# Taking 3 of 16 gathers of a turn off GpSimd: rows picked by one-hot matmuls in the second edge pass of a graph network kernel

## The chip, the cores and the metric

One NeuronCore of a Trainium2 chip. The metric is the device time of one execution in microseconds (us), the median of several. TensorE is PE in the rows, its weight loads PEld, VectorE DVE, ScalarE ACT, GpSimd POOL and SyncE SP.

## The reference

Four graph layers over 3125 nodes of 128 features and 100000 edges, sorted by destination. Behind each comes a residual and a layer norm. The second layer is the one that the change is in:

```python
msg = jnp.concatenate([x[src], edge_attr], axis=1)          # 128 + 32 features of each edge
h = jax.nn.leaky_relu(msg @ W1.T, negative_slope=0.01)       # 80 features
summed = jax.ops.segment_sum(h, dst, num_segments=3125)
deg = jax.ops.segment_sum(ones, dst, num_segments=3125)
mean_nbr = summed / jnp.maximum(deg, 1.0)[:, None]
out = leaky_relu(jnp.concatenate([x, mean_nbr], axis=1) @ W2.T + b2)
x = layernorm(x + out)
```

The first layer gathers rows of `x @ weight[edge_type]` by source and adds them by destination. The third (attention) and the fourth (sum, then projection) are done without gathers, by a matrix of edge counts.

## The kernel before

**Order.** It is written by hand: a program for each engine, with semaphores between them. No scheduler moves anything. The stages are: setup and the tables of layer 1; edge pass 0 (with the counting of pairs); node phase 1, which makes the table of messages `x @ W1a` (`table_msg`, 3125 rows of 80) five windows of 125 nodes at a time (a chunk, NC = 5 of them); edge pass 1; node phase 2; then two dense stages (L742) with their node phases.

**An edge pass.** Edges go in 196 groups of 512, four tiles (T) of 128 edges each. SLOTS = 4 groups make a turn, NI = 49 turns. For a slot of pass 1:

- ACT copies the slot's indices and keys (L448) once DVE has freed the slot; POOL issues four indirect DMAs (`gathers`, L386), each 128 rows of the table into `rows` (the tile `turns` of the trace).
- SP loads edge features (L297); PE transposes them (L653), ACT copies the result (L448), PE multiplies it by W1b (L655): `transpose_edges`. It is done one slot ahead.
- DVE (`build`, one slot ahead too): the one-hots of places (L1174), then product plus gathered rows (L1186), then the leaky ReLU (L1190).
- PE (`add_rows`, L674): four matmuls with the one-hots add the messages by destination in PSUM; DVE adds the result to `accT` (L1196) and frees the slot. Between two slots DVE loads registers with the slot's first node and count of visits (`load_packed`).

PE's order for slot b is: transpose and product of slot b + 1, then `add_rows` of b. DVE's is: `build` of b + 1, then the sum of b.

Of the kernel before, what the change touches and what calls it, by code (L numbers as in the profile page):

```python
# [4 lines left out]
F32 = mybir.dt.float32  # L5
# [8 lines left out]
P = 128  # L14
# [24 lines left out]
HOTS = 2 * T + 1  # L39
# [15 lines left out]
STEPS = {1: (8, 1), 2: (13, 8), 3: (12, 6), 4: (13, 0)}  # L55
ADDS_AFTER = {3: ((3, 6, 12), (2, 5)), 4: ((2, 6, 9, 12, 13), ())}


def resgnn(nc, x_in, src, dst, ea, etype, W0, Wself, b0, W1, W2, b2, Wg, att, bg, W3, b3, out):
    ctx = ExitStack()  # L60
    with ctx:
# [13 lines left out]
        def carve(buf, parts, at, cols, dt):  # L75
# [11 lines left out]
        wstart = sb("wstart", [P, NW])  # L87

# [19 lines left out]
                for n in range(4)]  # L108
# [27 lines left out]
        acc = sb("acc", [WIN, NW, ACCW])  # L136
# [24 lines left out]

        eas = carve(keys, P, 0, SLOTS * T * R, F32).rearrange("p (b r) -> p b r", b=SLOTS)
# [8 lines left out]
                              for n, (q, c) in enumerate(((WIN, F), (WIN, F), (WIN, F), (P, WIN), (P, WIN)))]  # L171
        rest = carve(shared, WIN, f5, CH * (F + HEADS), F32).rearrange("p (j f) -> p j f", j=CH)
# [10 lines left out]
        p3 = ps("p3", [P, 2, 512])  # L183
        dense_bank = [p2[0:WIN, j % 2, :] for j in range(CH)]
# [57 lines left out]
        s_rows = [sems(f"rows_in_{l}", range(SLOTS)) for l in range(4)]  # L242
# [8 lines left out]
        s_par = sems("slot_keys", (0, 1))  # L251
        s_xhot = sems("extra_onehots", (0, 1))
# [34 lines left out]

        def within(column):
            return nc.s_assert_within(column, 0, N - 1,
                                      skip_runtime_bounds_check_because="a window starts at a node")  # L290
# [3 lines left out]
        def edge_loads(sp):  # L294

            def load(b, start, parts):
                sp.dma_start(eas[0:parts, b, :],  # L297
                             ea[bass.ds(start, parts * T), :].rearrange("(p k) r -> p (k r)", k=T)
                             ).then_inc(s_eas[b], 16)

            with sp.Fori(0, NI - 1) as i:
# [57 lines left out]
        def _(pool):  # L359
# [15 lines left out]
            pool.memset(eps[:, :], EPS).then_inc(s_const, 1)  # L375

# [3 lines left out]
            def gathers(l):  # L380
                with pool.Fori(0, NI) as i:
                    for b in range(SLOTS):

                        hold(pool, "pool", s_iready[l], i * SLOTS + (b + 1))
                        for k in range(T):
                            pool.indirect_dma_start(  # L386
                                rows[:, b, k, 0:TABW[l]], None, tables[l].ap(),
                                bass.IndirectOffsetOnAxis(ap=idx[:, b, k:k + 1], axis=0),
                            ).then_inc(s_rows[l][b], 16)
# [17 lines left out]

            pool.wait_ge(s_copied[1], NC)
            pool.memset(accT[0:HID + 1, :], 0.0).then_inc(s_zeroed, 1)
            pool.wait_ge(s_tabout[1], TURN * NC)  # L410
# [4 lines left out]
            with pool.Fori(0, NC) as c:  # L415
                done = [0]

                def step(ins):
                    done[0] += 1
                    ins.then_inc(s_split_steps, 1)  # L420
                    hold(pool, "pool", s_split_steps, c * steps + done[0])
# [24 lines left out]
        def _(act):  # L446
# [15 lines left out]

            def edge_pass(l):
# [4 lines left out]
                with act.Fori(0, NI) as i:  # L468
                    for b in range(SLOTS):
# [5 lines left out]
                        if l == 1:  # L475

                            act.wait_ge(s_etp, g + 1)
                            to_sbuf(eaT[:, b % 2, :], p0[:, b % 2, 0:P]).then_inc(s_ets, 1)
                    if l == 1:
# [5 lines left out]
                                       accum_out=total[0:SB, bass.ds(i, 1)]).then_inc(s_total, 1)  # L485

# [82 lines left out]
            def node_chunk(n, c, between=(), more=False):  # L569
# [17 lines left out]
                if n in (1, 3):  # L587

                    act.wait_ge(s_tprod[n], c + 1)
                    act.wait_ge(s_tabfree[n], c + 1)  # L590
                    frm = flat(p1)[0:WIN, 0:CH * TABW[n]].rearrange("p (j f) -> p j f", j=CH)
# [49 lines left out]
        def _(pe):  # L641
# [8 lines left out]
            def transpose_edges(i, b):  # L650

                pe.wait_ge(s_eas[b], i * 16 + 16)
                pe.transpose(p0[:, b % 2, 0:P], eas[:, b, :], ident[:, :]).then_inc(s_etp, 1)  # L653
# [4 lines left out]
            def edge_pass(l):  # L658
# [41 lines left out]

                if l == 1:
                    transpose_edges(0, 0)
                with pe.Fori(0, NI - 1) as i:
                    for b in range(SLOTS):
                        if l == 1:
                            transpose_edges(*((i, b + 1) if b < SLOTS - 1 else (i + 1, 0)))
                        group(i, b)
                for b in range(SLOTS):
# [4 lines left out]
            def slow_pass(l):  # L713
# [3 lines left out]
                with pe.Fori(0, NI) as i:  # L717
                    for b in range(SLOTS):

                        pe.wait_ge(s_rows[l][b], i * (16 * T) + 16 * T)  # L720
# [194 lines left out]
        def _(dve):  # L915
# [239 lines left out]
            def edge_pass(l):  # L1155
# [8 lines left out]
                def onehots(par, keys, sources, places, s_built):  # L1164

                    if l == 0:
# [3 lines left out]
                        if sources is not None:  # L1170
                            for k in range(T):
                                dve.tensor_scalar(lohot[:, par, k, :], iota16[:, 0:SB + 1], sources[:, k:k + 1], None,  # L1172
                                                  ALU.is_equal).then_inc(s_built, 1)
# [3 lines left out]
                def build(i, b):  # L1177
# [4 lines left out]
                    if l == 1:  # L1182

                        dve.wait_ge(s_rows[l][b], i * (16 * T) + 16 * T)
                        dve.wait_ge(s_q, i * SLOTS + (b + 1))
                        dve.tensor_tensor(hbuf[:, par, :, 0:HID],  # L1186
# [4 lines left out]
                                                 hbuf[:, par, :, 0:HID], ALU.mult, ALU.max).then_inc(s_h, 1)  # L1191

# [50 lines left out]
                else:  # L1243
# [4 lines left out]
                    dve.sem_inc(s_free[1], SLOTS)  # L1248
                    build(0, 0)
                with dve.Fori(0, NI - 1) as i:  # L1250
                    for b in range(SLOTS):
                        group(i, b, (i, b + 1) if b < SLOTS - 1 else (i + 1, 0))
                for b in range(SLOTS):
                    group(NI - 1, b, (NI - 1, b + 1) if b < SLOTS - 1 else None)
                dve.wait_ge(s_added[l], sets * (NG + 2))
# [113 lines left out]
```

## Time and profile before

| | us |
|---|---|
| median of 3 runs | 2519.16 (2514.49 to 2520.83) |
| the profiled execution | 2515.72 |
| its span | 2513.8 |
| mean granted clock | 0.572 of 2.4 GHz |
| busy: PE, DVE, ACT, POOL | 1750.0, 1187.3, 452.3, 1554.2 |

Durations are those of the profiled execution, whose span is 1.9 us shorter than its own time. A granted clock of 0.50 is 1.2 GHz, 1.00 is 2.4 GHz. A row of a timeline gives start, duration, engine, line, operation, what is written and read, the count that it merges, and in brackets the engine's idle time before it and what ended that.

### The profile page before, as it was taken

What the parts mean: (1) busy time and instruction counts of PE and PEld (TensorE: products, weight loads), DVE (VectorE), ACT (ScalarE), POOL (GpSimd) and SP (SyncE); (2) the same over time, 40 slices, a digit from 0 to 9 for tenths busy, and PEclk for the clock granted to TensorE, in tenths of its full rate; (3) what the DMA queues carried; (4) which work ended last, traced back from release to release, by engine and by line L of the source; (5) the groups of instructions that cost most, each with busy time, mean ns of one, the idle gap of its engine ahead of it and who ended that gap; (6) DMA issues with size and microseconds to landing.
All of it is one profiled execution on the core that took longest, in us unless ns stands there. A gap on an engine that the chain in (4) does not pass through costs nothing.

```text
span 2513.8 us, 35185 instructions
## 1 busy us (share of the span) xinstructions
PE 1750.0 (70%) x7208; PEld 1223.1 (49%) x7209; DVE 1187.3 (47%) x3612; ACT 452.3 (18%) x1257; POOL 1554.2 (62%) x1613
## 2 busy tenths in 40 slices
PE   4788888888888888865565656656565565468696
PEld 2465656565665656553333333333333333347575
DVE  2566666666666666662222222222222223846556
ACT  2300000000000000011111112111111211444353
POOL 0477777777777777717777777777777774221000
PEclk9755555555555555565555555555555555579898
DMA  5411111111111111112222222211222221000000
GB/s 141 148 52 52 52 53 52 52 52 53 52 53 53 52 52 52 53 25 48 46 46 45 47 45 46 47 45 46 46 46 46 46 46 27 16 11 11 16 6 21
DMA packets 101614, 119.46 MB, mean 48 GB/s; under 512 B 33029, under 2 KB 72788, under 8 KB 101586
## 3 DMA queue, kind: packets, MB, share of 16 engines
q0 software_dynamic: 50176, 83.59, 13.6%
q1 hardware_dynamic: 50774, 34.34, 5.0%
q10 hardware_dynamic: 636, 1.20, 0.2%
q8 instruction: 12, 0.20, 0.0%
q14 instruction: 16, 0.13, 0.0%
HBM read 100.37 MB, written 18.65 MB: 47 GB/s over the span
## 4 chain that ended last, share of the span: by engine, by line
POOL 43%; issue 33%; PE 9%; DVE 8%; DMA 2%; ACT 2%; ACTq 1%; DVEq 0%; POOLq 0%; PEldq 0%; PEld 0%; SPq 0%
POOL turns L386 43%; PE p L742 6%; PE p L752 1%; DMA turns<-table_rel,idx 1%; PE p L674 1%; DMA counts<-in_edge_type 1%; ACT turns L448 1%; ACTq L505 1%; DMA turns<-table_msg,idx 1%; DVE shared L1300 1%; DVE shared L1101 0%; DVE shared L1090 0%; DVE shared L1089 0%; DVE acc L1304 0%; DVE small L1091 0%
## 5 line engine op out<-in xcount | busy, mean ns | idle before, releaser
L386 POOL DMA_INDIRECT turns<-table_msg,idx x784 | 740.3, 944 | 255.2 <-issue 233.1
L386 POOL DMA_INDIRECT turns<-table_rel,idx x784 | 742.4, 947 | 242.5 <-issue 241.9
L674 PE MATMUL p<-turns 128*128 128x25 f32 x1568 | 373.1, 391 | 187.3 <-DMA turns<-table_rel,idx 187.3
L674 PEld LDWEIGHTS p<-turns 128*128 128x128 f32 x1568 | 349.1, 328 | 284.6 <-DMA turns<-table_rel,idx 284.6
L674 PE MATMUL p<-turns,shared 128*81 128x25 f32 x1568 | 252.7, 315 | 321.6 <-DVE shared L1190 312.1
L674 PEld LDWEIGHTS p<-turns,shared 128*81 128x81 f32 x1568 | 229.0, 253 | 503.9 <-DVE shared L1190 491.5
L665 PE MATMUL p<-late 128*125 128x500 bf16 x784 | 437.2, 634 | 5.7 <-DVE turns L1174 5.0
L1186 DVE TENSOR_TENSOR shared<-p,turns 128x320 f32<-128x320 f32 x196 | 96.3, 492 | 513.0 <-DMA turns<-table_msg,idx 513.0
L655 PE MATMUL p<-w1b,keys 128*128 128x320 f32 x392 | 281.0, 821 | 71.9 <-ACT keys L448 71.9
L1168 DVE TENSOR_SCALAR late<-iota,turns 128x626 bf16<-128x626 f16 x784 | 268.9, 405 | 126.0 <-ACT turns L448 123.3
L667 PE MATMUL p<-late 128*125 128x125 bf16 x784 | 243.3, 310 | 0.0
L665 PEld LDWEIGHTS p<-late 128*125 128x125 bf16 x784 | 175.8, 224 | 117.5 <-issue 116.5
L448 ACT ACTIVATE idx<-keys 128x4 int32 x196 | 40.3, 206 | 909.2 <-DVEq L1227 908.8
L1174 DVE TENSOR_TENSOR turns<-iota,turns 128x100 f32<-128x100 f32 x392 | 102.2, 261 | 202.6 <-issue 201.9
L448 ACT ACTIVATE keys<-p 128x128 f32<-128x128 f32 x196 | 54.4, 277 | 791.8 <-PE p L653 791.8
L1196 DVE TENSOR_TENSOR early<-early,p 128x25 f32 (+1 forms) x392 | 68.8, 176 | 246.1 <-PE p L674 246.1
L667 PEld LDWEIGHTS p<-late 128*125 128x125 bf16 x784 | 180.2, 230 | 0.0
L1201 DVE TENSOR_TENSOR counts<-counts,p 125x500 f32 (+1 forms) x392 | 170.8, 478 | 0.0
L400 POOL CAST turns<-counts 125x3125 bf16 x10 | 29.7, 2969 | 226.3 <-PE p L742 177.0
L1172 DVE TENSOR_SCALAR late<-iota,turns 128x126 bf16<-128x126 f16 x784 | 167.7, 289 | 0.0
L655 PEld LDWEIGHTS p<-w1b,keys 128*128 128x128 f32 x392 | 97.8, 310 | 130.0 <-ACT keys L448 130.0
L742 PE MATMUL p<-late,turns 125*125 125x396 bf16 x625 | 109.8, 335 | 28.2 <-ACT turns L448 22.1
(174 smaller groups left out, 1553.4 us busy)
## 6 DMA issues: line engine op xcount, KB each, us to landing
turns<-table_rel,idx POOLq DMA_INDIRECT x784, 2.5
turns<-table_msg,idx POOLq DMA_INDIRECT x784, 2.4
keys<-in_edge_attr SPq DMA_DIRECT2D x195, 64.0 KB, 1.8
table_rel<-counts SPq DMA_DIRECT2D x25, 448.0 KB
table_att<-shared SPq DMA_DIRECT2D x5, 288.8 KB
x<-in_x SPq DMA_DIRECT2D x1, 1400.0 KB
table_sum<-shared SPq DMA_DIRECT2D x5, 280.0 KB
out<-x SPq DMA_DIRECT2D x5, 280.0 KB
```

What stands on the lines that cost most here:

```text
L386: pool.indirect_dma_start(rows[:, b, k, 0:TABW[l]], None, tables[l].ap(), bass.IndirectOffsetOnAxis(ap=idx[:, b, k:k + 1], axis=0),).then_ ...
L448: return act.activation(to, frm, ACT.Copy)
L655: pe.matmul(p1[:, b % 2, 0:T * HID], eaT[:, b % 2, :], w1b[:, :, :].rearrange("p k h -> p (k h)"), start=True, stop=True).then_inc(s_q, 1)
L665: pe.matmul(p0[0:SB, par, 0:KEYS - SB], lohot[:, par, k, 0:SB], keyhot[:, par, k, 0:KEYS - SB], start=(k == 0), stop=(k == T - 1))
L667: pe.matmul(p1[0:SB, par, 0:SB], lohot[:, par, k, 0:SB], keyhot[:, par, k, KEYS - SB:KEYS], start=(k == 0), stop=(k == T - 1))
L674: last = pe.matmul(p2[0:wide, par, 0:VW], what, hot[:, par, k, :], start=(k == 0), stop=(k == T - 1))
L742: last = pe.matmul(dense_bank[j][:, 0:wide], cbf[cbf_slot[j]][:, h, :], parts[l][:, h, 0:wide], start=(h == 0), stop=(h == VW - 1))
L1168: dve.tensor_scalar(keyhot[:, par, k, :], iota16[:, :], keys[:, k:k + 1], None, ALU.is_equal).then_inc(s_built, 1)
L1172: dve.tensor_scalar(lohot[:, par, k, :], iota16[:, 0:SB + 1], sources[:, k:k + 1], None, ALU.is_equal).then_inc(s_built, 1)
L1174: dve.tensor_tensor(hot[:, par, :, :], iota[:, 0:VW].unsqueeze(1).to_broadcast([P, T, VW]), places.unsqueeze(2).to_broadcast([P, T, VW]), ...
L1186: dve.tensor_tensor(hbuf[:, par, :, 0:HID], p1[:, par, 0:T * HID].rearrange("p (k h) -> p k h", k=T), rows[:, b, :, 0:HID], ALU.add).then_ ...
L1201: dve.tensor_tensor(pairs, pairs, bank.rearrange("p (h d) -> p h d", d=VW), ALU.add).then_inc(s_done, 1)
```

## The change

In pass 1, slot PB = 2 of every turn gathers only tile 0 (PK = 1). The rows of its tiles 1 to 3 are picked by matmuls:

- In node phase 1 POOL splits the message table into three bf16 pieces (`split_messages`, five operations a chunk), which stay in SBUF as `ypieces`, 25 windows of 125 nodes by 240 columns.
- SP loads the 512 sources of the slot into all 125 partitions (`load_sources`); ACT casts those of the three tiles to f16 less 1562 (`source_row`, 384 elements).
- DVE makes the one-hots of a window, 125 nodes by 3 x 128 edges, in one comparison: 25 a turn, 7 and 6 behind slot 0, 6 and 6 behind slot 1 (`source_onehots`).
- PE multiplies them with the pieces: 25 windows x 3 tiles = 75 matmuls of 240 columns into three PSUM banks, in one run behind slot 2 (`pick_rows`), for slot 2 of the turn to come. A first run stands ahead of the loop.
- DVE adds the three pieces into `rows` behind slot 0's one-hots (`read_picked`, two reductions).

In pass 0 the four comparisons of the low digit (`lohot`) become one `tensor_tensor` over all four tiles. The transposed edge features move from `p0` to a free part of `p1`.

```diff
+PB = 2
+PK = 1
+PT = T - PK
+PIECES = 3 * HID
...
+PQ = (0, 7, 13, 19, NW)
...
+            sp.wait_ge(s_prod[1], NC + 1)
+            sp.wait_ge(s_steps[1], STEPS[1][0] * NC)
+            load_sources(PB * GE)
             with sp.Fori(0, NI - 1) as i:
                 for b in range(SLOTS):
                     sp.wait_ge(s_free[1], i * SLOTS + (b + 1))
                     load(b, i * (SLOTS * GE) + b * GE, P)
+                    if b == 0:
+                        sp.wait_ge(s_srow, i + 1)
+                        load_sources(i * (SLOTS * GE) + (SLOTS + PB) * GE)
...
-                        for k in range(T):
+                        for k in range(by_pool(l, b)):
                             pool.indirect_dma_start(
...
+            def split_messages(c):
...
+                hold(pool, "pool", s_tab[1], c + 1)
+                rows_in = tabs[:, :, 0:HID]
...
+                step(1, pool.tensor_copy(part[0], rows_in))
+                step(2, pool.tensor_tensor(yleft[:, :, :], rows_in, part[0], ALU.subtract))
+                step(3, pool.tensor_copy(part[1], yleft[:, :, :]))
+                step(4, pool.tensor_tensor(yleft[:, :, :], yleft[:, :, :], part[1], ALU.subtract))
+                step(5, pool.tensor_copy(part[2], yleft[:, :, :]))
...
+            def source_row(s):
+                act.wait_ge(s_src_in, s * TURN + TURN)
+                act.activation(srow[:, :, :], sbc[:, PK:T, :], ACT.Identity, bias=middle[:, 0:1]).then_inc(s_srow, 1)
...
+                def pick_rows(s, q):
+                    if q == 0:
+                        pe.wait_ge(s_pread, s * 2 + 1)
+                    pe.wait_ge(s_shot, s * NW + PQ[q + 1])
+                    for w in range(PQ[q], PQ[q + 1]):
+                        for t in range(PT):
+                            last = pe.matmul(picked[t], srchot[:, w, t, :], ypieces[:, w, :],
+                                             start=(w == 0), stop=(w == NW - 1))
+                    last.then_inc(s_picked, 1)
...
                         group(i, b)
+                        if l == 1 and b == PB:
+                            for q in range(4):
+                                pick_rows(i + 1, q)
...
+                def source_onehots(s, q):
+                    dve.wait_ge(s_srow, s + 1)
+                    for w in range(PQ[q], PQ[q + 1]):
+                        dve.tensor_scalar(srchot[:, w, :, :], srow[:, :, :], nodes[:, w:w + 1], None,
+                                          ALU.is_equal).then_inc(s_shot, 1)
...
+                def pick_ahead(i, b, more):
+                    for q in {0: (0, 1), 1: (2, 3)}.get(b, ()):
+                        if more:
+                            dve.wait_ge(s_picked, i * 4 + (q + 1))
+                            source_onehots(i + 1, q)
+                    if b == 0:
+                        read_picked(i)
```

How it stands on the engines. On PE before, between `add_rows` of slot 2 and that of slot 3 in the loop of pass 1 (L653 is the transpose for the next turn's slot 0, L655 its product):

```order
L674 MATMUL p<-turns,shared 81x25 x3
...
L652 ISA
L653 MATMUL p<-ident,keys 128x128 [waits edge_features_in_0]
L654 ISA
L655 MATMUL p<-w1b,keys 128x320 [waits edge_features_transposed_in_sbuf]
```

The same place on PE now (L752 was L674, L731 was L653, L733 was L655; in L786 `late` is the one-hots, `acc` the pieces):

```order
L752 MATMUL p<-turns,shared 81x25 x3
...
L783 ISA [waits picked_rows_read]
L786 MATMUL p<-acc,late 128x240 [waits source_onehots]
L786 MATMUL p<-acc,late 128x240 x20
...
L786 MATMUL p<-acc,late 128x240 x17
L730 ISA
L731 MATMUL p<-ident,keys 128x128 [waits edge_features_in_0]
L732 ISA
L733 MATMUL p<-w1b,keys 128x320 [waits edge_features_transposed_in_sbuf]
```

The 75 matmuls stand ahead of the transpose and product of the next turn's slot 0. On DVE before, from the sum of slot 0 to the product's addition of slot 2:

```order
L1196 TENSOR_TENSOR early<-early,p 81x25
...
L282 TENSOR_LOAD ranges
L282 ISA x2
L1180 REGISTER_ALU
L1174 TENSOR_TENSOR turns<-iota,turns 128x100 [waits slot_keys_1]
L1186 TENSOR_TENSOR shared<-p,turns 128x4x80 [waits edge_products,rows_in_1_2]
```

The same place on DVE now (L1321 was L1196, L1271 was L1174, L1285 was L1186):

```order
L1321 TENSOR_TENSOR early<-early,p 81x25
...
L1296 TENSOR_SCALAR late<-srow,nodes 125x384 [waits source_rows_cast]
L1296 TENSOR_SCALAR late<-srow,nodes 125x384 x6
L1296 TENSOR_SCALAR late<-srow,nodes 125x384 [waits source_rows_cast,source_chunks_picked]
L1296 TENSOR_SCALAR late<-srow,nodes 125x384 x5
L1301 REGISTER_ALU
L1302 TENSOR_REDUCE turns<-p 128x2x80 [waits source_chunks_picked]
L1305 TENSOR_REDUCE turns<-p 128x80
...
L1271 TENSOR_TENSOR turns<-iota,turns 128x100 [waits slot_keys_1]
...
L1285 TENSOR_TENSOR shared<-p,turns 128x4x80 [waits picked_rows_read]
```

Thirteen comparisons and two reductions stand ahead of slot 2's messages; the other twelve comparisons stand behind slot 1's sum.

## Rows read from the trace of the kernel before

**Rows 1.** The page, part 4: the chain that ended last, by line.

```profile
POOL turns L386 43%; PE p L742 6%; PE p L752 1%; DMA turns<-table_rel,idx 1%; PE p L674 1%; DMA counts<-in_edge_type 1%; ACT turns L448 1%; ACTq L505 1%; DMA turns<-table_msg,idx 1%; DVE shared L1300 1%; DVE shared L1101 0%; DVE shared L1090 0%; DVE shared L1089 0%; DVE acc L1304 0%; DVE small L1091 0%
```

**Rows 2.** Stages by window: PE, PEld, DVE, ACT, POOL busy, clock, DMA.

```profile
1140.00:2110.00 970.00, 583.27 (x2136) 344.41 (x2134) 258.70 (x775) 182.77 (x678) 733.53 (x777) 0.50 0.20 46
```

**Rows 3.** Groups by form, 1140 to 2110 us: busy, mean ns, idle before.

```profile
L386 POOL DMA_INDIRECT turns<-table_msg,idx x777 | 733.6, 944 | 236.8 <-issue 231.6 <-ACT idx L448 5.2
L1186 DVE TENSOR_TENSOR shared<-p,turns 128x320 f32<-128x320 f32 x194 | 95.4, 492 | 506.8 <-DMA turns<-table_msg,idx 506.8
```

**Rows 4.** Timeline, node phase 1 into pass 1, and 48 turns later.

```profile
1130.18 0.50 ACT L448 ACTIVATE shared<-p 125x400 f32<-125x400 f32 x1 [2.13 <-PE p L865]
1137.09 1.43 PE L655 MATMUL p<-w1b,keys 128*128 128x320 f32 x2 [0.37 <-ACT keys L448]
1142.28 1.29 PE L674 MATMUL p<-turns,shared 128*81 128x25 f32 x8 [1.75 <-DVE shared L1190]
...
2101.48 1.26 PE L674 MATMUL p<-turns,shared 128*81 128x25 f32 x8 [1.65 <-DVE early L1196]
...
2118.78 0.18 DVE L1196 TENSOR_TENSOR early<-early,p 81x25 f32 x1 [1.52 <-PE p L674]
```

**Rows 5.** Dense stages: a timeline row, then a group of weight loads.

```profile
2331.80 12.84 PE L742 MATMUL p<-late,turns 125*125 125x396 bf16 x75 [1.78 <-DVE shared L1300]
...
L742 PEld LDWEIGHTS p<-late,turns 125*125 125x125 bf16 x625 | 85.3, 138 | 50.5 <-ACT turns L448 22.4 <-DVE shared L1300 7.4
```

**Rows 6.** PE where the clock rose: timeline, then windows of 1 us.

```profile
2226.80 23.41 PE L742 MATMUL p<-late,turns 125*125 125x396 bf16 x125 [22.14 <-ACT turns L448]
...
1120.55 2.38 PE L865 MATMUL p<-w1a,shared 128*125 128x80 f32 x10 [0.78 <-ACT shared L448]
...
1125.00:1126.00 1.00, 0.14 (x1) 0.85 0.45 103
1128.00:1129.00 1.00, 0.77 (x6) 0.86 0.00 0
2231.00:2232.00 1.00, 1.00 (x7) 0.89 0.00 0
```

**Rows 7.** Timeline of a slot in pass 1, DVE, then PE.

```profile
1301.11 0.49 DVE L1186 TENSOR_TENSOR shared<-p,turns 128x320 f32<-128x320 f32 x1 [2.69 <-DMA turns<-table_msg,idx]
...
1302.05 0.17 DVE L1196 TENSOR_TENSOR early<-early,p 81x25 f32 x1
1303.52 0.26 DVE L1174 TENSOR_TENSOR turns<-iota,turns 128x100 f32<-128x100 f32 x1 [1.31 <-issue]
...
1302.18 1.29 PE L674 MATMUL p<-turns,shared 128*81 128x25 f32 x8 [1.61 <-DVE shared L1190]
1303.29 0.46 PE L653 MATMUL p<-ident,keys 128*128 128x128 f32 x1
1304.12 1.43 PE L655 MATMUL p<-w1b,keys 128*128 128x320 f32 x2 [0.37 <-ACT keys L448]
```

**Rows 8.** Timeline of DVE in pass 0: comparisons of 626 and 126 elements.

```profile
106.72 1.42 DVE L1168 TENSOR_SCALAR late<-iota,turns 128x626 bf16<-128x626 f16 x4 [1.25 <-issue]
108.05 0.73 DVE L1172 TENSOR_SCALAR late<-iota,turns 128x126 bf16<-128x126 f16 x4
108.70 0.25 DVE L1174 TENSOR_TENSOR turns<-iota,turns 128x100 f32<-128x100 f32 x1
```

**Rows 9.** The reduction of three pieces in the dense stages.

```profile
L1300 DVE TENSOR_REDUCE shared<-p 125x132 f32<-125x396 f32 x25 | 14.3, 571 | 34.9 <-PE p L742 31.8 <-DVE early L1148 0.8 <-DVE x L1103 0.8
```

**Rows 10.** The gathers of pass 0, 130 to 1080 us.

```profile
L386 POOL DMA_INDIRECT turns<-table_rel,idx x760 | 719.5, 947 | 231.6 <-issue 231.6
```

**Rows 11.** Groups after pass 1: DVE beside and away from POOL's splitting.

```profile
L1064 DVE TENSOR_TENSOR shared<-shared,x 125x640 f32<-125x640 f32 x4 | 6.4, 1599 | 0.5
L1074 DVE TENSOR_TENSOR shared<-shared,x 125x640 f32<-125x640 f32 x5 | 4.1, 825 | 0.6
L429 POOL TENSOR_TENSOR keys<-keys,late 125x660 f32<-125x660 f32 x5 | 8.6, 1722 | 0.9 <-POOL late L428 0.9
```

More of the change, by code:

```diff
@@ L160, in resgnn @@
         lohot = carve(late, P, 2 * T * (KEYS + 1) * 2, 2 * T * (SB + 1), BF16).rearrange("p (a k n) -> p a k n", a=2, k=T)
+        srchot = carve(late, WIN, 0, NW * PT * P, BF16).rearrange("p (w t e) -> p w t e", w=NW, t=PT)
+        yleft = carve(turns, WIN, NG * 3 * T * 4, CH * HID, F32).rearrange("p (j f) -> p j f", j=CH)
         eas = carve(keys, P, 0, SLOTS * T * R, F32).rearrange("p (b r) -> p b r", b=SLOTS)
@@ L183, in resgnn @@
         p3 = ps("p3", [P, 2, 512])
+        picked = [t[:, 0:PIECES] for t in (p0[:, 0, :], p0[:, 1, :], p3[:, 0, :])]
         dense_bank = [p2[0:WIN, j % 2, :] for j in range(CH)]
@@ L241, in resgnn @@
         s_iready = sems("slot_indices", range(4))
-        s_rows = [sems(f"rows_in_{l}", range(SLOTS)) for l in range(4)]
+        s_rows = [sems(f"rows_in_{l}", range(SLOTS)) for l in range(3)]
         s_hot = sems("onehots", range(4))
@@ L286, in load_flag, with by_pool @@
             return eng.value_load(flag[0:1, 0:1], min_val=0, max_val=1)
+        def by_pool(l, b):
+            return PK if l == 1 and b == PB else T
         def within(column):
@@ L406, in _, with step @@
             gathers(0)
+            def split_messages(c):
+                def step(n, ins):
+                    ins.then_inc(s_split_steps, 1)
+                    hold(pool, "pool", s_split_steps, c * 5 + n)
+                hold(pool, "pool", s_tab[1], c + 1)
+                rows_in = tabs[:, :, 0:HID]
+                part = [ypieces[:, bass.ds(c * CH, CH), m * HID:(m + 1) * HID] for m in range(3)]
+                step(1, pool.tensor_copy(part[0], rows_in))
[3 more added lines that the diff above has]
+                step(5, pool.tensor_copy(part[2], yleft[:, :, :]))
+                pool.sem_inc(s_ysplit)
+            pool.sem_inc(s_ysplit)
+            with pool.Fori(0, NC - 1) as c:
+                split_messages(c)
             pool.wait_ge(s_copied[1], NC)
             pool.memset(accT[0:HID + 1, :], 0.0).then_inc(s_zeroed, 1)
+            split_messages(NC - 1)
             pool.wait_ge(s_tabout[1], TURN * NC)
@@ L420, in step @@
                     ins.then_inc(s_split_steps, 1)
-                    hold(pool, "pool", s_split_steps, c * steps + done[0])
+                    hold(pool, "pool", s_split_steps, c * steps + (done[0] + 5 * NC))
                 hold(pool, "pool", s_first, c * 2 + 2)
@@ L485, in edge_pass @@
                                        accum_out=total[0:SB, bass.ds(i, 1)]).then_inc(s_total, 1)
+                with act.Fori(0, NI - 1) as i:
+                    iteration(i, True)
+                iteration(NI - 1, False)
             def slow_pass(l):
@@ L707, in edge_pass @@
                         group(i, b)
+                        if l == 1 and b == PB:
+                            for q in range(4):
+                                pick_rows(i + 1, q)
                 for b in range(SLOTS):
@@ L1248, in edge_pass @@
                     dve.sem_inc(s_free[1], SLOTS)
+                    dve.sem_inc(s_pread)
+                    dve.wait_ge(s_ysplit, NC + 1)
+                    for q in range(4):
+                        source_onehots(0, q)
                     build(0, 0)
```

67 lines of the change are left out of this document (56 added, 11 removed).

## The prediction

> **What bounds the kernel now.** I read the page first. In the chain that ended last one line of POOL, L386, the gather of 128 table rows, has 43%, and the next line, PE's L742, 6% [rows 1]. By stages, the second edge pass (1140 to 2110 us, about 49 turns of four slots) has POOL busy 734 of 970 us, PE 583 and DVE 259, at granted clock 0.50 throughout, which is the lower level, 1.2 GHz [rows 2]. By groups of that pass, a gather is 944 ns long, and the idle time before it is issue, not a wait: 236.8 us over 777, so 0.305 us each [rows 3]. A gather therefore costs 1.25 us, a slot of four 4.99 us. Matmul L674 stands at the first slot of the first turn at 1142.28 and 48 turns later at 2101.48 [rows 4]: 959.2/48 = 19.98 us a turn, sixteen gathers exactly. The other engines wait for the gathers: DVE's L1186 waits 506.8 us for the rows [rows 3], 2.6 us a slot. So gathers do bound this pass, and 13 of them would need 13 x 1.248 = 16.2 us.
>
> **What is removed.** Three gathers of a turn: 3.74 us of POOL, 48 x 3.74 = 180 us if nothing else became late. The rest of this part is what becomes late.
>
> **The matmuls added.** 75 a turn, bf16, 240 columns, stationary 128 columns, in one run behind slot 2. No row has 240 columns. The nearest is L742, 396 columns: 75 of them in 12.84 us at the high clock, 0.171 each; 5% over one column a cycle at 2.4 GHz (396/2.4 = 0.165) [rows 5]. In proportion 240 columns take 0.104 us at 2.4 GHz, and 240/1.2 = 0.200 at 1.2. Ends: the weight load, 138 ns long in the same stage [rows 5], as the pace at the high clock, or nothing dearer than 240/2.4 = 0.100. I take 0.104, since in L742 the load was hidden. The clock at the run's start is low. In the trace it rose 4.3 us after L742 began its first burst (2226.80 to 2231.1), and 4.7 us after L865 began at 1120.55 (to 1125.3: the window's mean is 0.85) [rows 6]. With 4.3: 21.5 matmuls in 4.3 us, 53.5 at 0.104 in 5.5, a run of **9.8 us** (9.9 with 4.7; 11.7 with the load's pace; 15.0 if it never rose; 7.8 all high). I put it at the low clock again a little after: the rise of 1125.3 was gone at 1128.7, although PE was busy for 0.77 us of that one [rows 6].
>
> **Where the run lies.** On PE's queue, so all of it counts unless PE had that much idle time in a place that can be moved. PE does have it: it waits 1.6 us before each L674 [rows 7]. But the order of a turn ties it. The transpose of the next slot's edge features, and so the product that DVE's L1186 needs, stand behind the run on PE; DVE sits idle for most of the run. And the one-hots of the next run stand on DVE behind slots 0 and 1, and slot 2's messages stand behind the first 13 of them. So a turn is a chain that alternates between the two. I lay it out from the end of a run, at 0:
>
> - PE: transpose, ACT's copy, product L655. From the transpose's start to the product's 0.83 us, product 1.43 [rows 7], the product at the high clock half of that: done at 1.45.
> - DVE: L1186 and L1190; L1196, the sum, starts 0.94 after L1186: 2.4. To the next one-hot L1174 1.47 us (1302.05 to 1303.52), which is "issue": the register loads between slots; 3.9. L1174 0.26, L1186 to L1196 0.94 again, L1196 0.17 [rows 7]: 5.3. PE's product for slot 1 is ready at about 3.2, so it is DVE that is late.
> - 13 one-hots of 384 elements, f16 to bf16. Nearest: 626 elements, four in 1.33 us from start to start (106.72 to 108.05), 0.333 each, and 126 elements 0.163 (108.05 to 108.70) [rows 8]. Between them 0.25; ends 0.16 and 0.34. 13 x 0.25 = 3.25: 8.6. The register loads of slot 2 lie under these.
> - Two reductions of the picked rows, 480 and 240 elements from PSUM. L1300 takes 571 ns for 396 and works like these [rows 9]; at 1.04 ns an element, 0.66 + 0.41 = 1.07: 9.7 (lower end 0.6, if they overlap).
> - L1174 0.26, and from L1186's start to PE's L674 1.07 (1301.11 to 1302.18): 11.0. PE, done with slot 3's product at 5.3 + 1.11 + 0.83 + 1.43 = 8.7, has waited 2.3 us. 1.11 us after L674's start (to the next transpose [rows 7]) the run starts: 12.1.
> - The run: 9.8. **Turn: 21.9 us** against 19.98.
>
> The other 12 one-hots (3.0 us) are done by 15, before the run reaches them, and cost nothing; if they were at their upper end, still nothing. POOL needs 16.2 us and gets slots free 5 to 10 us ahead. ACT's cast of the source row (384 elements; 400 elements took 0.50 us in L448 [rows 4]) stands behind slot 1's copy and is done some 15 us before DVE reads it. SP now waits for that cast before the two broadcast loads, with the edge-feature loads queued behind it, and gets it a turn early; the DMA share is 0.20 [rows 2]. All of this is free while it stays a turn ahead.
>
> A rule bears on DVE's one-hots. In the first pass DVE issues eight of the L1168/L1172 form a slot, 2.2 us of 5, while POOL gathers, and POOL's gather stays at 947 ns with 231.6/760 = 0.305 between [rows 10], as in the pass without them. The Trainium skill, "SBUF — State Buffer", section "SBUF: two separate sides", says that such a VectorE operation shuts GpSimd out of the shared port and so holds up the descriptors of a GpSimd DMA. By the row the gathers stay at 16.2 us a turn and are hidden, and the sum below stands; by the rule it would be that of rival 4. The trace does not agree with the rule here.
>
> **Once, not per turn.** Before the first turn PE makes the first run: it starts after slot 0's product, L655, near 1138.2 (the splitting of the last chunk on POOL is five operations of 400 elements, each at most 1722 ns x 400/660 = 1.04 us, from 1130.7 on; I take 4.3 us, so one-hots from 1135.1 [rows 4, 11]). It ends at 1148.0. Of the first turn, product and messages of slot 0 are made already: 2.8 us less. The last turn has no one-hots and no run: slot 2's L674 at 11.0 - 3.25 = 7.7, slot 3's one PE step (1.11 + 0.83 + 1.43 = 3.4) later, its end 1.3 behind: 12.4. The pass ends at 1148.0 + 48 x 21.9 - 2.8 + 12.4 = 2208.8; before it ended at 2119.0 [rows 4]. In node phase 1 POOL now splits beside DVE. In node phase 2, where POOL splits today, DVE's L1064 takes 1599 ns instead of the 825 of L1074, the same operation [rows 11]; about 1.3 us for each of four chunks, +5. In the first pass one comparison of 504 elements (0.6 us) takes the place of four (0.86): off the path, since that pass is at its gathers too (950 us for 760, 1.25 each [rows 10]); worth 0.
>
> **Sum.** +90 for the pass, of which 48 x (21.9 - 19.98) = 92 are the turns and -2 the rest, and +5: together +95 us. The profiled execution took 2515.7 us, so 2611; the median of the runs is 3.4 above it: **2614 us**. Other turns T give 48 x (T - 19.98) + 3. A measurement of this kernel can tell about 0.3% from no change.
>
> **Rivals.**
> 1. *The clock stays high over the whole turn* (faster). Speaks for it: a gap of 1.78 us left it high, for the 75 matmuls behind it ran at 0.171 [rows 5]. Against: between runs PE does 4 slots in 12 us and stands still for some 2 us before slot 2, a thinner load than that after 1125.3, where it fell [rows 6]. Then the run is 7.8 and L674's step 0.55: turn 19.3, -33 + 3, and 2 for the first run: 2487. It decides only if DVE's part stays at or under 12 us, since the clock doesn't touch DVE. Chance 0.11.
> 2. *The gathers stay the bound* because both chains hide: turn 16.2, -180 + 3: 2342. Only if PE's order let the next slots pass the run, which the order forbids. 0.05.
> 3. *The run is dearer*, paced by weight loads (turn 23.8, +183 + 3: 2705) or never at 2.4 GHz (turn 27.1, +342 + 3: 2864). 0.12, mostly the former.
> 4. *The one-hots hold up the gathers*, each for its 0.25 us: turn 16.2 + 25 x 0.25 = 22.5, +121 + 3: 2643. Against: the 947 ns of [rows 10]. 0.05.
> 5. *DVE's part shrinks by 2 us* (0.16 us a one-hot, reductions overlapped): turn 20.0 and no change. 0.06.
> The forecast, turn 20.5 to 23: 0.61, by itself 2547 to 2667.
> Slower: 0.61 + 0.12 + 0.05 = 0.78. Same 0.06. Faster 0.16. The range reaches from between 1 and 5 (2530) up to just under 3 (2700).
>
> **What would show it.** A turn, from L674 of slot 0 to the next, near 21.9 us; POOL with idle time of 4 to 6 us a turn that ends with ACT's indices, not "issue"; the run 9 to 10 us long, its first 3.9 to 4.7 at clock 0.50; DVE's idle time moved from the gathers to PE's product; PE waiting 2 to 3 us for DVE before slot 2's L674. I am wrong if the gap between DVE's slots vanishes, if the clock in the pass reads near 1.00, or if the run takes over 11 us.

## The result, and the profile of the changed kernel

The changed kernel takes **2777.59 us** (2774.86 to 2777.74, 4 runs) beside 2518.84 of the kernel before (2514.49 to 2520.83): a ratio of 1.1027, interval 1.1008 to 1.1046. It is slower, as forecast, but by 262 us of span where 95 were forecast, and it lies outside the range of 2530 to 2700.

First the page of the changed kernel: PE's clock and POOL in 40 slices (69.4 us each), the chain that ended last, then groups, as in [rows 1, 3].

```profile
POOL 0577777777777775554455444544455445131010
PEclk9755555555555555777777776677767776559999
...
POOL turns L427 23%; PE p L786 17%; DVE late L1296 5%; DMA turns<-table_msg,idx 4%; PE p L838 4%; PE p L752 3%; DVE shared L1285 2%; PE p L848 1%; DVE turns L1302 1%; DVE shared L1289 1%; DMA turns<-table_rel,idx 1%; DMA counts<-in_edge_type 1%; ACT turns L509 1%; ACTq L581 1%; DVE turns L1305 1%
...
L427 POOL DMA_INDIRECT turns<-table_msg,idx x637 | 619.1, 972 | 609.9 <-ACT idx L509 419.8
L786 PE MATMUL p<-acc,late 125*128 125x240 bf16 x3675 | 477.3, 302 | 0.1
L1285 DVE TENSOR_TENSOR shared<-p,turns 128x320 f32<-128x320 f32 x196 | 95.0, 484 | 475.8 <-PE p L733 320.4
```

Before, one line had 43% of the chain. Now PE, POOL and DVE share it. The group of gathers tells the story: POOL is idle for as long as it works, and most of that idle time ends with a copy of indices on ACT, not with "issue". Then the second pass as one window (1150 to 2360 us, columns as in [rows 2]), and the waits between 1160 and 2340 us (us in total, times, longest):

```profile
1150.00:2360.00 1210.00, 922.27 (x5750) 678.45 (x5750) 592.02 (x2089) 215.58 (x723) 610.58 (x628) 0.72 0.18 42
...
POOL turns L427 <- ACT idx L509: 407.2, 65, 9.8
DVE shared L1285 <- PE p L733: 314.0, 48, 7.5
...
DVE shared L1285 <- DMA turns<-table_msg,idx: 143.8, 46, 3.4
```

The last two rows are the pattern of a turn: DVE waits once for PE's product (48 times, 6.5 us each) and once again for the gathers (46 times, 3.1 us each). The forecast had only the first. One turn in the timeline, all engines:

```profile
1524.55 9.39 PE L786 MATMUL p<-acc,late 125*128 125x240 bf16 x75
1533.78 0.28 PE L731 MATMUL p<-ident,keys 128*128 128x128 f32 x1
1534.42 0.81 PE L733 MATMUL p<-w1b,keys 128*128 128x320 f32 x2 [0.37 <-ACT keys L509]
1548.19 1.29 PE L752 MATMUL p<-turns,shared 128*81 128x25 f32 x8 [2.27 <-DVE shared L1289]
...
1535.34 0.49 DVE L1285 TENSOR_TENSOR shared<-p,turns 128x320 f32<-128x320 f32 x1 [6.34 <-PE p L733]
1541.48 0.49 DVE L1285 TENSOR_TENSOR shared<-p,turns 128x320 f32<-128x320 f32 x1 [3.09 <-DMA turns<-table_msg,idx]
1542.89 3.27 DVE L1296 TENSOR_SCALAR late<-srow,nodes 125x384 bf16<-125x384 f16 x13 [0.31 <-issue]
1546.09 0.64 DVE L1302 TENSOR_REDUCE turns<-p 128x160 f32<-128x480 f32 x1
1546.97 0.25 DVE L1271 TENSOR_TENSOR turns<-iota,turns 128x100 f32<-128x100 f32 x1
...
1534.09 0.28 ACT L509 ACTIVATE keys<-p 128x128 f32<-128x128 f32 x1 [12.86 <-PE p L731]
1534.33 0.21 ACT L509 ACTIVATE idx<-srcT 128x4 int32 x1
...
1535.35 0.94 POOL L427 DMA_INDIRECT turns<-table_msg,idx  x1 [8.54 <-ACT idx L509]
```

Read ACT's two rows. It waits 12.86 us for L731, the transpose of slot 0's edge features, which stands behind the run on PE. The copy of slot 1's indices is the next instruction on ACT's queue. Their buffers had been free for long, but POOL gets them only at 1535.3, after 8.54 us with nothing to do; the rows of slot 1 land at 1541.5, while DVE was ready at 1538.4.

Here the forecast's chain of a turn is set against this one, from run end to run end (each stretch from the start of the first instruction named):

| stretch | forecast | measured |
|---|---|---|
| run's end to DVE's L1285, slot 0 | 1.45 | 1.56 |
| to L1285 of slot 1 | 2.7 | 6.14, of which 3.09 waits for gathers |
| to the first of 13 one-hots | 1.15 | 1.41 |
| 13 one-hots | 3.25 | 3.20 |
| two reductions | 1.07 | 0.88 |
| L1271 to PE's L752 of slot 2 | 1.33 | 1.22 |
| L752 to the run | 1.11 | 1.12 |
| the run | 9.8 | 9.23 (mean of 49: 9.48 between first and last start) |
| turn | 21.9 | 24.76 (mean 25.07) |

And here is the pass as a whole, the forecast with its +5 for the node phase put ahead of the first run:

| | forecast | measured | difference |
|---|---|---|---|
| first run ends | 1153.0 | 1161.7 | +8.7 |
| last run ends, 48 turns later | +1048.4 | +1201.4 | +153.0 |
| pass ends | +12.4 | +18.4 | +6.0 |

These add up to 167.7 us, and the whole span missed by 2775.9 - 2608.8 = 167.1. So all of it is in three places, nine tenths of it in the turns. The first 8.7 are made up like this: the last gather of pass 0 starts 9.5 us later than before (1089.62 beside 1080.15), the node phase cost 2.1 less than the +5, the first one-hots then start 3.1 later than forecast, since they wait for ACT's source row, and ACT waits 6.51 us for the load of the sources, and from them to the run's end it takes 11.1 us where 12.9 stood.

### The profile page after: what moved, and what is told of

Same layout as the page of the kernel before. It is cut to its first block, busy times and chain, and to the rows that moved or that the text cites. A ratio compares the mean times of both kernels' runs of the same rounds, so it can differ in the third digit from the quotient of the medians.

```text
span 2775.9 us, 44121 instructions
## 1 busy us (share of the span) xinstructions
PE 2095.6 (75%) x10883; PEld 1562.5 (56%) x10884; DVE 1511.8 (54%) x4347; ACT 487.5 (18%) x1306; POOL 1462.7 (53%) x1493
## 4 chain that ended last, share of the span: by engine, by line
PE 27%; POOL 23%; issue 22%; DVE 17%; DMA 6%; ACT 2%; DVEq 1%; ACTq 1%; POOLq 0%; SPq 0%; PEldq 0%; PEld 0%
POOL turns L427 23%; PE p L786 17%; DVE late L1296 5%; DMA turns<-table_msg,idx 4%; PE p L838 4%; PE p L752 3%; DVE shared L1285 2%; PE p L848 1%; DVE turns L1302 1%; DVE shared L1289 1%; DMA turns<-table_rel,idx 1%; DMA counts<-in_edge_type 1%; ACT turns L509 1%; ACTq L581 1%; DVE turns L1305 1%
## 5 line engine op out<-in xcount | busy, mean ns | idle before, releaser
L427 POOL DMA_INDIRECT turns<-table_msg,idx x637 | 619.1, 972 | 609.9 <-ACT idx L509 419.8
L427 POOL DMA_INDIRECT turns<-table_rel,idx x784 | 751.2, 958 | 242.6 <-issue 241.7
L752 PE MATMUL p<-turns 128*128 128x25 f32 x1568 | 373.0, 391 | 196.6 <-DMA turns<-table_rel,idx 196.6
L752 PEld LDWEIGHTS p<-turns 128*128 128x128 f32 x1568 | 349.1, 328 | 293.8 <-DMA turns<-table_rel,idx 293.8
L786 PE MATMUL p<-acc,late 125*128 125x240 bf16 x3675 | 477.3, 302 | 0.1
L786 PEld LDWEIGHTS p<-acc,late 125*128 125x128 bf16 x3675 | 410.6, 113 | 61.0 <-issue 1.0
L752 PEld LDWEIGHTS p<-turns,shared 128*81 128x81 f32 x1568 | 188.0, 211 | 352.2 <-DVE shared L1289 275.1
L752 PE MATMUL p<-turns,shared 128*81 128x25 f32 x1568 | 209.7, 281 | 217.5 <-DVE shared L1289 191.0
L1285 DVE TENSOR_TENSOR shared<-p,turns 128x320 f32<-128x320 f32 x196 | 95.0, 484 | 475.8 <-PE p L733 320.4
L1296 DVE TENSOR_SCALAR late<-srow,nodes 125x384 bf16<-125x384 f16 x1225 | 306.8, 323 | 29.7 <-issue 25.1
L733 PE MATMUL p<-w1b,keys 128*128 128x320 f32 x392 | 212.3, 633 | 72.2 <-ACT keys L509 72.2
L1321 DVE TENSOR_TENSOR early<-early,p 128x25 f32 (+1 forms) x392 | 69.2, 176 | 269.2 <-PE p L752 264.7
L509 ACT ACTIVATE idx<-keys 128x4 int32 (+1 forms) x196 | 40.3, 206 | 917.2 <-DVEq L1352 916.8
L1271 DVE TENSOR_TENSOR turns<-iota,turns 128x100 f32<-128x100 f32 x392 | 99.0, 253 | 118.9 <-ACT turns L509 72.8
```

Of the source, the lines that this page charges most:

```text
L427: pool.indirect_dma_start(rows[:, b, k, 0:TABW[l]], None, tables[l].ap(), bass.IndirectOffsetOnAxis(ap=idx[:, b, k:k + 1], axis=0),).then_ ...
L509: return act.activation(to, frm, ACT.Copy)
L733: pe.matmul(p1[:, b % 2, 0:T * HID], eaT[:, b % 2, :], w1b[:, :, :].rearrange("p k h -> p (k h)"), start=True, stop=True).then_inc(s_q, 1)
L752: last = pe.matmul(p2[0:wide, par, 0:VW], what, hot[:, par, k, :], start=(k == 0), stop=(k == T - 1))
L786: last = pe.matmul(picked[t], srchot[:, w, t, :], ypieces[:, w, :], start=(w == 0), stop=(w == NW - 1))
L1285: dve.tensor_tensor(hbuf[:, par, :, 0:HID], p1[:, par, 0:T * HID].rearrange("p (k h) -> p k h", k=T), rows[:, b, :, 0:HID], ALU.add).then_ ...
```

## The experiments

There are three theories. **A**: ACT's order. The run on PE holds up ACT at the feature copy, and the next slot's indices stand behind it; else the chain of the forecast is right. **Its rival**: the gathers have nothing to do with it, and the run or the one-hots simply cost more than the chain says. **C**: the new comparison of the low digit in pass 0, a `tensor_tensor` of 504 elements, holds up gathers, which explains the 9 us before the second pass.

### ACT one slot ahead

`slot_ready` is the index copy and the key copy of a slot; each slot now issues that of the slot behind it, ahead of its own feature copy.

```diff
+                if l == 1:
+                    slot_ready(0, 0)
                 def iteration(i, more):
                     for b in range(SLOTS):
                         g = i * SLOTS + b
-                        slot_indices(l, g, b)
-                        to_sbuf(parg[:, b, :, :], ...).then_inc(s_par[l], 1)
+                        if l == 0:
+                            slot_ready(g, b)
+                        elif more or b < SLOTS - 1:
+                            slot_ready(g + 1, (b + 1) % SLOTS)
                         if l == 1:
                             act.wait_ge(s_etp, g + 1)
```

> The changed kernel with one thing moved: in the second edge pass ACT copies indices and keys of slot g + 1 before it waits for the transposed edge features of slot g (before: its own slot's, behind the wait for the former slot's). Nothing is left out. Theory A: a turn takes 25.1 us and not 21.9 because ACT's copy of slot 1's indices stands behind its wait for slot 0's transpose, which stands behind the run of matmuls on PE; so POOL idles some 9 us and slot 1's rows come 7.7 us after the run's end. Then this order gives a turn near 22, 2777 - 48 x 3.1 = about 2628 us, and DVE's addition for slot 1 waits for PE's product, not for a gather. Theory B: the matmul run, the one-hots and the port they take are what costs, and the late gathers only fill time that is lost anyway. Then the turn stays within 0.5 us of 25.1, 2755 to 2780 us.

2639.46 us (2632.24 to 2641.24, 4 runs), ratio to the kernel before 1.0477 (1.0458 to 1.0496). Turns of 22.22 us. These are the waits of this kernel over 1160 to 2340 us (in the kernels with ACT ahead L739 is the transpose, L741 the product, L1293 DVE's addition and L760 `add_rows`):

```profile
ACT keys L509 <- PE p L739: 764.2, 195, 11.3
DVE shared L1293 <- PE p L741: 329.0, 48, 7.6
POOL turns L427 <- ACT idx L509: 257.9, 91, 4.7
...
DVE shared L1293 <- DMA turns<-table_msg,idx: 14.6, 7, 5.2
```

DVE's wait for gathers fell from 143.8 us in 46 waits to 14.6 in 7, and its wait for the product stands about as it was (329.0 us beside 314.0). The order of three copies on an engine that is busy for 18% of the time was worth 138 us. With it gone the turn is within 0.3 us of the forecast's 21.9: theory A. POOL still idles, as a chain of 22 us has 5 to spare over the gathers. A control is the kernel before with the same edit:

> A control: the kernel before with ACT's copies of indices and keys one slot ahead in the second pass and nothing else. There POOL is never without indices (5.2 us in all), so nothing comes of it: 2514 to 2519 us. Were ACT's order a gain of its own, 2500 or less, the gain of the one-tile kernel would not be the matmuls'.

2517.72 us (10 runs), ratio 0.9999 (0.999 to 1.0008): where no run stands in PE's order, ACT's order is worth nothing.

### Twelve matmuls instead of 75, four comparisons instead of 25

Each of these two kernels leaves work of the changed kernel out, so that the picked rows are incomplete or wrong; only their times count. First, twelve matmuls:

```diff
-                    for w in range(PQ[q], PQ[q + 1]):
+                    for w in range(PQ[q + 1] - 1 if few else PQ[q], PQ[q + 1]):
```

> The changed kernel with the loop's run cut from 75 matmuls to 12, the last window of each quarter; the picked rows are then incomplete. Theory A: the run stands in a chain with what follows it, so its length comes off in full, 9.4 - 2.4 us, less about 1 because the clock no longer rises for the slots behind it: turn 18 to 19 us, 2435 to 2485 us. Were the gathers the bound, a turn would be 16.2 us, 2350. A rival in which the run lies beside other work gives a turn over 22 us, over 2630.

2477.12 us (2 runs), ratio 0.9841 (0.9821 to 0.9861); turns of 18.81 us, the run 2.59. The run became 6.9 us shorter and the turn 6.3: the run is a link of the chain almost us for us. Second, four comparisons:

```diff
-                    for w in range(PQ[q], PQ[q + 1]):
+                    for w in range(PQ[q], PQ[q] + 1 if few else PQ[q + 1]):
                         dve.tensor_scalar(srchot[:, w, :, :], srow[:, :, :], nodes[:, w:w + 1], None,
```

> The changed kernel with 4 one-hot comparisons in each turn of the loop in place of 25, the first window of each quarter; the picked rows are then wrong. Theory A: the 13 behind slot 0 stand in the chain, the 12 behind slot 1 do not. 11 fewer at 0.25 us: turn 22.3 us, 2777 - 132 = about 2645. A rival in which DVE's work lies beside the gathers gives no change, 2770 to 2780; one in which all 25 count gives 2777 - 48 x 21 x 0.25 = 2525.

2635.28 us (2 runs), ratio 1.0469 (1.0448 to 1.049); turns of 22.09, 2.98 less. Eleven of the 13 comparisons in the stretch behind slot 0 are gone, 2.75 us at 0.25, and the run of matmuls was 9.02 us beside 9.48. So both are links, at about the forecast's prices. The rival falls: each turn was 3.2 us over the forecast, ACT's order alone gave back 2.85 of that, and 0.3 is all that is left for the links. The run also shows what the comparisons do to the gathers. Here is a group of this kernel, 1160 to 2000 us, then of the one with ACT ahead:

```profile
L427 POOL DMA_INDIRECT turns<-table_msg,idx x494 | 467.6, 947 | 370.1 <-ACT idx L509 219.5 <-issue 150.6
```

```profile
L427 POOL DMA_INDIRECT turns<-table_msg,idx x497 | 491.8, 990 | 349.1 <-ACT idx L509 200.8 <-issue 148.2
```

With four comparisons of 25 a gather takes 947 ns on the mean. With all of them it takes 973 in the changed kernel over the same stretch, which is the like case, and 990 with ACT ahead, where the gathers lie elsewhere against the comparisons.

### The comparison of pass 0 alone

The kernel before with only this edit:

```diff
-                            for k in range(T):
-                                dve.tensor_scalar(lohot[:, par, k, :], iota16[:, 0:SB + 1], sources[:, k:k + 1], None,
-                                                  ALU.is_equal).then_inc(s_built, 1)
+                            dve.tensor_tensor(lohot[:, par, :, :],
+                                              iota16[:, 0:SB + 1].unsqueeze(1).to_broadcast([P, T, SB + 1]),
+                                              sources.unsqueeze(2).to_broadcast([P, T, SB + 1]), ALU.is_equal
+                                              ).then_inc(s_built, 1)
```

> The kernel before with the first pass's edit alone: one comparison of 504 elements per slot for the low digit in place of four of 126. In the changed kernel and in every variant of it run so far the first pass ended 9 to 12 us later than before, with 17 to 21 gathers of over 1150 ns where before had none. Theory C: this edit does it (its operation has two inputs in SBUF, and a gather issued beside it is now and then held up). Then 2516.9 + 9 to 11 = 2526 to 2528 us, and some 20 such gathers. Theory D: something else of the change does it, a longer program or the late loads, and this edit is free as predicted: 2515 to 2518 us and no such gathers.

2527.07 us (2523.94 to 2536.19, 6 runs), ratio 1.004 (1.0027 to 1.0054). The last gather of pass 0 starts at 1090.0, before at 1080.2. Here are the group of its gathers, 130 to 1080 us, and one place in the timeline:

```profile
L386 POOL DMA_INDIRECT turns<-table_rel,idx x751 | 721.2, 960 | 228.8 <-issue 225.7 <-ACT idx L448 3.0
```

```profile
235.04 0.97 POOL L386 DMA_INDIRECT turns<-table_rel,idx  x1 [0.30 <-issue]
236.32 1.74 POOL L386 DMA_INDIRECT turns<-table_rel,idx  x1 [0.30 <-issue]
238.37 0.94 POOL L386 DMA_INDIRECT turns<-table_rel,idx  x1 [0.30 <-issue]
...
236.40 0.67 DVE L1171 TENSOR_TENSOR late<-iota,turns 128x504 bf16<-128x504 f16 x1
```

In [rows 10] the mean is 947. Fourteen of the 784 gathers took over 1150 ns here, none in the kernel before, and each of the fourteen overlaps this operation. Over 944 ns each they add up to 9.4 us, and 13 ns more on the mean, times 784, is 10 us: the whole delay. Two hundred other gathers overlap the operation too and took at most 1053 ns, and what sets the fourteen apart is when they began: ten, of 1.74 us each, began 0.074 to 0.082 us before it (two others in that range took 0.97), and four, of 1.24 to 1.48 us, began 0.19 to 0.24 us behind its start. None of the 106 that began 0.044 to 0.072 us before it took over 0.97. The new comparison takes DVE 0.59 us from start to start, the old four 0.65 [rows 8] (the prediction had 0.86), which nobody waited for; the bound engine paid. This is theory C. What the two engines share in such a moment no run here shows.

### Fewer tiles by matmul

Three kernels follow: one tile by matmul (PK = 3) with ACT ahead, then the same with the old comparison in pass 0, then two tiles (PK = 2) with both.

```diff
-PK = 1
+PK = 3
```

> Both orders right and less moved: ACT one slot ahead as above, and only one of the 16 tiles picked by matmuls (25 a turn of 240 columns, 25 one-hots of 128 elements), 15 gathers. Theory A: the chain through the run is then 11 us plus 25 x 0.2 = 5 us at the low clock, under the gathers' 15 x 1.248 = 18.7 us, so the turn is 18.7 and the time 2519 - 60 for the turns + 15 for the start of the pass = about 2475. Theory B (the run and the one-hots cost as such): the turn stays over 20 us, 2540 or more.

2472.63 us (2468.13 to 2476.36, 4 runs), ratio 0.9817 (0.9801 to 0.9834); turns of 18.83: fifteen gathers at 0.950 + 0.305 = 1.255 us. The gathers bound this one.

> One tile by matmuls with ACT one slot ahead, as in the last run of the former set, and the four comparisons of the low digit put back in the first pass. Under C the first pass gives back 9 to 11 us: 2472.6 - 10 = about 2462 us. Under D it stays at 2470 to 2475. In either case the turn of the second pass is bound by 15 gathers, 18.8 us.

2469.38 us (5 runs), ratio 0.9807 (0.9794 to 0.982), a miss: 2462 was expected. The last gather of pass 0 does start at 1080.5 again, 10.2 us earlier than in the kernel with the new comparison. The medians give 3 us, with intervals of 3 to 4 us either way that overlap, and the profiled spans 9.3. But the profiled execution was the slowest of the four of one kernel (2476.36) and the fastest of the five of the other (2467.06), so the 9.3 is in good part chance, and the first-pass gain does not show in full in the medians.

> Two tiles by matmuls (50 a turn, one-hots of 256 elements), 14 gathers, ACT one slot ahead, the old comparisons in the first pass. The chain from the run's end to the next run's start was 12.5 us with three tiles and 13 x 0.25 for one-hots; with 0.20 each and a smaller reduction 11.5. The run: 4.3 us at the low clock, then 28.5 matmuls at 0.104, 7.3. Turn 18.8, the same as with one tile, against 17.5 for the gathers: 2460 to 2475 us. Were gathers still the bound it would be 2400 to 2410.

2464.15 us (4 runs), ratio 0.9788 (0.9774 to 0.9802); turns of 18.81, where 14 gathers need 17.7 (0.957 + 0.305 each). Here the chain bounds, with a run of 6.85 us.

### The comparisons spread over both places

If the chain bounds, work should leave the stretch behind slot 0, where it is a link, for that behind slot 1, where the run ahead of DVE hides it. Three tiles first, with ACT ahead and the old comparison, then two tiles.

```diff
-                    for q in {0: (0, 1), 1: (2, 3)}.get(b, ()):
+                    for q in {0: (0,), 1: (1, 2, 3)}.get(b, ()):
```

> The changed kernel with ScalarE copying the keys and indices one slot ahead (the version that gave turns of 22.2 us and 2639 us) and the old two-step comparison in the first edge pass, and with the one-hot comparisons of a turn spread: those of quarter 0 stay behind slot 0, those of quarters 1 to 3 are issued behind slot 1, before the turn's last slots are worked off. Three tiles of 16 by matmul as before. If VectorE's one-hots are links of the turn's chain, each comparison taken out of the stretch between slot 0 and the run shortens the turn by its 0.25 us: 6 of 13 leave it, 1.5 us, so turns of about 20.7 us and, with the old comparison worth 9 us, 2639 - 9 - 72 = about 2558 us. Rival: the chain only moves (the comparisons behind slot 1 delay the slots behind it by as much), turns stay at 22.2 us and the time at about 2630 us.

2549.23 us (2547.22 to 2551.49, 4 runs), ratio 1.013 (1.0113 to 1.0147). Turns of 20.58. This is DVE in the kernel's timeline (L1303 is the comparison, L1309 the reduction):

```profile
1508.67 1.82 DVE L1303 TENSOR_SCALAR late<-srow,nodes 125x384 bf16<-125x384 f16 x7 [0.50 <-issue]
1510.42 0.65 DVE L1309 TENSOR_REDUCE turns<-p 128x160 f32<-128x480 f32 x1
...
1512.77 4.39 DVE L1303 TENSOR_SCALAR late<-srow,nodes 125x384 bf16<-125x384 f16 x18 [0.21 <-issue]
```

Seven are left in the chain; eighteen, 4.39 us, lie beside the run, where no cost of theirs shows. The turn fell by 1.64 us from the 22.22 with ACT ahead, 0.27 for each of the six comparisons moved.

> The same spread with two tiles of a turn by matmul and 14 gathered (the unspread version of it gave turns of 18.8 us and 2464 us). If the comparisons are links of the chain: about five of them leave the stretch, 18.8 - 1.2 = 17.6 us a turn, where 14 gathers at 1.25 us, 17.5 us, would become the bound: 2464 - 56 = about 2408 us. Rival: the chain only moves, or TensorE's own work is the bound: turns stay at 18.8 us and the time at 2464 us.

**2414.90 us** (2413.68 to 2416.77, 4 runs), ratio 0.9597 (0.9581 to 0.9613) to the kernel before: 4% faster. Turns of 17.83 us. Its gathers over 1160 to 2340 us, and four in a row:

```profile
L427 POOL DMA_INDIRECT turns<-table_msg,idx x674 | 651.7, 967 | 205.5 <-issue 193.9 <-ACT idx L509 11.6
```

```profile
1510.57 0.94 POOL L427 DMA_INDIRECT turns<-table_msg,idx  x1 [0.30 <-issue]
1511.82 0.94 POOL L427 DMA_INDIRECT turns<-table_msg,idx  x1 [0.31 <-issue]
...
1515.57 1.01 POOL L427 DMA_INDIRECT turns<-table_msg,idx  x1 [0.30 <-issue]
1516.89 0.95 POOL L427 DMA_INDIRECT turns<-table_msg,idx  x1 [0.30 <-issue]
```

Fourteen times (0.967 + 0.305) is 17.8: the gathers bound the pass again, and of their idle time only 11.6 us is not issue.

> The spread two-tile version, with ScalarE's first index copy of the second edge pass put ahead of its first source row. That touches only the start of the pass, where the gathers waited for indices that stood behind a source row waiting for its load: 0 to 5 us less than the spread version, and turns unchanged. If the start of the pass is set by the source load and its one-hots instead, no difference.

2412.87 us (2410.46 to 2421.36, 4 runs), ratio 0.9587 (0.9571 to 0.9603), no different from the kernel without the edit. From the last gather of pass 0 to the first of the second pass it is now 59.6 us, beside 62.2, yet the first L760 of the pass comes 72.3 us behind that gather, as without the edit (72.4): the source load, its one-hots and the first run set the start.

## Why the prediction missed

**The sign and the mechanism held; a link was left out.** The forecast said that the turn becomes a chain alternating between PE and DVE, and laid out each link. Its total of 21.9 us is what the kernel does once ACT is out of the way (22.22). Nor did the sign hang on the missed link: with ACT ahead the kernel is still 4.8% slower than before, where the forecast had 3.8%.

**The step that failed** reads: "POOL needs 16.2 us and gets slots free 5 to 10 us ahead." The slots were free, but a gather needs its indices too, and ACT copies them behind a wait for PE's transpose. The prediction had named that very transpose as standing behind the run, and had said what it holds up on DVE; it did not ask what is queued behind the wait on ACT. POOL's idle time was announced as 4 to 6 us "that ends with ACT's indices" and was 8.5 on the mean, at most 9.8; it was taken for slack and it was the path. Its price: DVE's wait for gathers is 3.1 us a turn, and taking ACT's order out of the path gave back 2.85, which is 137 of the 153 us in the turns.

**The end of the pass** took 18.4 us where 12.4 stood, and the same step explains a part. In the last turn DVE waits for gathers twice, 3.33 us before slot 1 and 3.54 before slot 3; the forecast had neither. With ACT ahead the end still takes 16.3 us: the wait before slot 1 is gone, and one of 4.99 us before slot 3 is left, since POOL begins that slot's gathers only after 4.30 us in which the profile shows nothing to wait for. Its cause stays open.

**The edit in pass 0** was put at 0, "off the path, since that pass is at its gathers too". It lengthened some gathers of the engine that bounds the pass: 9.5 us in the changed kernel, and alone 9.4 us, a ratio of 1.004. Work beside the bound engine is not hidden if it makes that engine slower.

**Rival 4** did not come true. It had each comparison hold up the gathers for its 0.25 us, 6.25 a turn; 13 gathers of 973 ns in place of 947 are 0.3. Of the one-hots the forecast said that the trace of before did not agree with the Trainium skill ("SBUF — State Buffer", section "SBUF: two separate sides"). In pass 1 the traces agree in direction, and now and then in full. In the changed kernel 293 gathers overlapped comparisons and took 0.998 us on the mean, about half of them 1.03 to 1.08; the other 344 took 0.950, and the longest of all took 1.25. With ACT ahead eight gathers took 1.74 to 1.96 us, and the first of the pass 5.13, until 0.1 us behind the last of a row of 25 comparisons:

```profile
1153.88 5.83 DVE L1304 TENSOR_SCALAR late<-srow,nodes 125x384 bf16<-125x384 f16 x25 [4.41 <-ACT srow L527]
1154.70 5.13 POOL L427 DMA_INDIRECT turns<-table_msg,idx  x1 [3.96 <-ACT idx L509]
```

The same section has a VectorE operation with two inputs in SBUF contend with a GpSimd operation that reads SBUF, whichever starts first holding the port; the fourteen gathers of pass 0 fit the contention, but ten of them had started 0.07 to 0.08 us before the comparison and were lengthened by 0.80 all the same.

**Right in size**: the run, 9.48 us between its first and last start (9.8 forecast); a one-hot, 0.25; the reductions, 0.88 (1.07); the gap between DVE's slots with its register loads, 1.69 in the turn shown (1.47); PE's wait of 2.27 us ahead of slot 2 (2 to 3).

**The clock** is shown by windows of this turn, whose run begins at 1524.55: a mean of 0.63 from 1524 to 1529 is 3.7 us at the low level, so it rose about 3.1 us after the run began (4.3 forecast), and it stayed high longer than forecast, into slot 1:

```profile
1524.00:1529.00 5.00, 5.00 (x35) 4.17 (x35) 4.02 (x17) 0.00 (x0) 2.20 (x3) 0.63 0.16 38
1529.00:1534.00 5.00, 5.00 (x50) 4.61 (x47) 0.00 (x0) 0.00 (x0) 0.00 (x0) 1.00 0.04 12
1538.00:1543.00 5.00, 2.15 (x15) 1.45 (x15) 1.44 (x5) 0.56 (x3) 3.78 (x5) 0.84 0.20 46
1543.00:1548.00 5.00, 2.56 (x10) 1.32 (x9) 4.96 (x18) 2.00 (x5) 3.85 (x4) 0.50 0.40 97
```

What it was worth that it stayed up so long, no run shows. The node phase cost 2.9 us where 5 stood. ACT's cast of the source row took 0.98 us where 0.50 was the measure, and was done 5 us before DVE read it, not 15; that was still early enough.

**Open**: why a gather is lengthened only when it begins at certain moments, why the medians of the version with one tile gave back only 3 us of pass 0's 10, and what POOL waits for in the last turn. A version that makes the three pieces' run short enough for 13 gathers to bound was not tried.

## What to carry to other kernels

When work is put into one engine's order, list for every wait on that engine's results what is queued behind the waiting instruction, also on engines that look idle: ACT was busy for 18% of the time and its order was worth 138 us. Work beside a bound engine is free only if it leaves that engine's own operations as they were: look at their mean duration with and without it, and at the longest of them. And before giving up a change that made a chain, see which of its links can be moved to where the chain waits anyway: the same edit with two tiles, ACT a slot ahead, the old comparison in pass 0 and the one-hots moved is 4% faster than the kernel before.

## What the runs showed of the hardware

A gather of 128 rows on GpSimd took 0.944 us on the mean in the kernel before, where VectorE makes no such comparisons in that pass. In the changed kernel it took 0.998 on the mean beside comparisons of 384 elements from f16 to bf16, 1.03 to 1.08 for about half of them; with ACT ahead eight of 637 took 1.74 to 1.96 and one 5.13. Beside a `tensor_tensor` of 504 elements with both inputs in SBUF fourteen of 784 took 1.24 to 1.74, by the moment at which they began. Between 1529.06 and 1533.68, at the high clock, the run's matmuls of 240 columns start 0.1025 us apart, a shade under the 0.104 forecast from [rows 5], and at the low clock at the run's start 0.200. ACT's cast of 384 int32 elements to f16 took 0.98 us, twice the 0.50 of an f32 copy of 400 [rows 4]; it took 0.75 for 256 elements and 0.52 for 128.
